# Store pieces of tile 3 and of the last tile in a pairwise bilinear kernel

## The diff under test

Only the lists of stores differ. Tile 3 is stored in five pieces in place of three. The last tile (tile 15) is stored in the usual three pieces in place of nine. The lists of tiles 0, 1 and 2 keep their content, and the computation is the same.

```diff
     STORES = [(5, 4, 15), (9, 0, 4), (10, 15, F - 1)]
-    LAST = [(2, 7, 12), (4, 5, 7), (4, 12, 14), (5, 4, 5), (5, 14, 15), (7, 2, 4), (9, 0, 2), (9, 15, 17), (10, 17, F - 1)]
-    FIRST = [(0, 8, 9), (0, 10, 11), (1, 7, 8), (1, 11, 12), (2, 9, 10)] + LAST[1:]
+    THIRD = [(2, 7, 12), (5, 4, 7), (5, 12, 15), (9, 0, 4), (10, 15, F - 1)]
+    SECOND = [(2, 7, 12), (4, 5, 7), (4, 12, 14), (5, 4, 5), (5, 14, 15), (7, 2, 4), (9, 0, 2), (9, 15, 17), (10, 17, F - 1)]
+    FIRST = [(0, 8, 9), (0, 10, 11), (1, 7, 8), (1, 11, 12), (2, 9, 10)] + SECOND[1:]
...
     def stores_of(t):
-        return FIRST if t == 0 else LAST if t in (1, 2, TILES - 1) else STORES
+        return FIRST if t == 0 else SECOND if t in (1, 2) else THIRD if t == 3 else STORES
```

## What the kernel has to compute

```python
r_x: (2048, 26, 32) fp32;  W: (325, 32, 32) fp32;  b: (325, 32) fp32
v_i, v_j = x[:, i_idx, :], x[:, j_idx, :]       # 325 pairs, i < j
t = jnp.einsum('bpd,ped->bpe', v_i, W) + b[None, :, :]
return t * v_j                                  # (2048, 325, 32) fp32
```

## The kernel as it stood

| | |
|---|---|
| Median of 3 runs | 254.87 us (254.53 to 255.18) |
| The profiled execution | 254.43 us, span in the profile 252.6 us |
| TensorE / GpSimd / VectorE / ScalarE busy | 83% / 73% / 68% / 57% |
| Transfers | 97.68 MB, mean 387 GB/s |
| Queue of the loads and stores | its packets took 93.7% of 16 engines' span |
| Stores of 2816, 1504 and 880 KB | 12 each, median 13.7, 13.7 and 15.6 us from issue to landing |

### One profiled run, no edit

One profiled execution on the slowest core, in us unless ns is written; L12 is line 12 of the kernel. 1 busy time (PEld: TensorE's weight loads), 2 busy tenths in 40 slices (PEclk: granted clock), 3 DMA queues, 4 the chain that ended last, 5 costly groups with the idle time before them and its releaser, 6 DMA issues.

```text
span 252.6 us, 3900 instructions
## 1 busy us (share of the span) xinstructions
PE 210.9 (83%) x1308; PEld 168.9 (67%) x1308; DVE 171.6 (68%) x329; ACT 143.0 (57%) x236; POOL 185.3 (73%) x163
## 2 busy tenths in 40 slices
PE   6676998989898989999999999998989898994000
PEld 2553776868686868787777777786868686873000
DVE  4899985768586776767685867676768586786000
ACT  3897284566666566565665747575665666451000
POOL 5047479899897979797979797979798897747000
PEclk9889599999999999999999999999999999999555
DMA  6999649999989999999999999999999999999981
GB/s 250 334 415 336 252 196 362 412 416 412 415 343 398 369 422 450 422 432 415 410 437 418 431 416 427 423 419 424 421 424 420 415 440 424 418 433 419 412 340 45
DMA packets 14615, 97.68 MB, mean 387 GB/s; under 512 B 2053, under 2 KB 2821, under 8 KB 10757
## 3 DMA queue, kind: packets, MB, share of 16 engines
q1 hardware_dynamic: 14325, 97.15, 93.7%
q10 hardware_dynamic: 272, 0.31, 0.4%
HBM read 12.18 MB, written 85.20 MB: 386 GB/s over the span
## 4 chain that ended last, share of the span: by engine, by line
PE 49%; POOL 18%; ACT 9%; issue 8%; DMA 4%; DVE 3%; SPq 1%; POOLq 1%
PE slot L447 23%; PE slot L439 18%; POOL out_sb L220 11%; PE turned L431 8%; POOL x_parts L210 7%; ACT t_sb L283 6%; DMA out_sb<-in_L_rec_W_dram 2%; ACT W_stack L256 2%; DMA b_sb<-in_L_rec_b_dram 2%; DVE W_stack L350 1%; DVE out_sb L360 1%; SPq L171 1%; ACT x_stack L275 1%; POOLq L99 1%; ACT x_parts L267 0%
## 5 line engine op out<-in xcount | busy, mean ns | idle before, releaser
L360 DVE TENSOR_TENSOR out_sb<-slot,x_sb 128x544 f32<-128x544 f32 (+18 forms) x306 | 153.2, 555 | 55.0 <-PE slot L447 52.0
L220 POOL TENSOR_TENSOR out_sb<-t_sb,x_sb 128x672 f32<-128x672 f32 (+2 forms) x94 | 120.3, 1304 | 33.3 <-ACT t_sb L283 33.3
L447 PE MATMUL slot<-W_stack,x_stack 128*128 128x512 f32 (+15 forms) x560 | 141.7, 364 | 3.2 <-DVE W_stack L350 3.2
L431 PE MATMUL turned<-ident_r,x_parts 128*128 128x128 f32 x400 | 107.6, 339 | 14.1 <-POOL x_parts L210 6.4
L439 PE MATMUL slot<-bias_rows,ones 128*128 128x512 bf16 x336 | 114.3, 389 | 1.0 <-DVE out_sb L360 0.9
L447 PEld LDWEIGHTS slot<-W_stack,x_stack 128*128 128x128 f32 x560 | 98.3, 195 | 15.8 <-issue 3.2
L431 PEld LDWEIGHTS turned<-ident_r,x_parts 128*128 128x128 f32 x400 | 78.8, 201 | 21.8 <-ACT x_stack L275 16.2
L275 ACT ACTIVATE x_stack<-turned 128x512 fp32r<-128x512 f32 (+1 forms) x112 | 59.9, 550 | 56.8 <-PE turned L431 56.8
L210 POOL TENSOR_TENSOR x_parts<-x_sb,x_parts 128x448 fp32r<-128x448 f32 (+2 forms) x60 | 64.3, 1083 | 12.6 <-ACT x_parts L267 12.6
L283 ACT ACTIVATE t_sb<-slot 128x1024 f32<-128x1024 f32 x47 | 48.2, 1025 | 24.8 <-PE slot L447 23.0
L439 PEld LDWEIGHTS slot<-bias_rows,ones 128*128 128x128 bf16 x336 | 32.0, 97 | 20.3 <-DVE out_sb L360 1.6
(11 more groups left out here) (12 smaller groups left out, 3.6 us busy)
## 6 DMA issues: line engine op xcount, KB each, us to landing
out_dram<-out_sb SPq DMA_DIRECT2D x12, 2816.0 KB, 13.7
out_dram<-out_sb SPq DMA_DIRECT2D x12, 1504.0 KB, 13.7
out_dram<-out_sb SPq DMA_DIRECT2D x12, 880.0 KB, 15.6
x_sb<-in_r_x_dram SPq DMA_DIRECT2D x16, 416.0 KB, 12.2
out_dram<-out_sb SPq DMA_DIRECT2D x3, 1280.0 KB, 7.9
out_dram<-out_sb SPq DMA_DIRECT2D x4, 784.0 KB, 6.5
out_dram<-out_sb SPq DMA_DIRECT2D x4, 720.0 KB, 6.7
out_dram<-out_sb SPq DMA_DIRECT2D x4, 624.0 KB, 7.8
```

What stands on the lines that cost most here:

```text
L220: last = nc.gpsimd.tensor_tensor(out_sb[t % 2][:, a:a + w], t_sb[n % 2][:, at:at + w], x_sb[t % RING][:, i + 1:F, :].rearrange("p f d -> p ...
L360: last = nc.vector.tensor_tensor(out_sb[t % 2][:, a:a + w], slot[(t * NU + u) % SLOTS][:, at:at + w], x_sb[t % RING][:, i + 1:F, :].rearra ...
L431: done = nc.tensor.matmul(turned[j % T_BANKS][:, at:at + P], x_parts[t % 2][:, i, :, :].rearrange("p r d -> p (r d)"), ident_r[:, :], star ...
L447: done = nc.tensor.matmul(slot[(t * NU + u) % SLOTS][:, a:z], x_stack[t % 2][:, place[i] * P:(place[i] + 1) * P], W_stack[:, unit_at[u] + ...
```

## Expected

The prediction took the kernel's end to be bound by its stores. From 254.9 us it took 0.5 for the hole at tile 3 and 0.4 for larger last-tile pieces, giving 254.0 us, range 252.9 to 255.1 us.

## On the chip

The edit hardly moved the run time (-0.24%).

The changed kernel takes 254.00 us (median of 15 runs, 253.03 to 254.61) beside 254.53 us of the kernel before in the same series (15 runs, 253.78 to 255.23). The ratio is 0.9976, with a 95% interval of 0.9966 to 0.9987: 0.6 us less, clear of noise and under 0.3%.

What follows compares the result with a forecast made beforehand.

Steps and rivals of the forecast that it cites:

- The end is bound by the stores, and sooner arithmetic buys nothing.: End of kernel: arithmetic done by about 232 us, transfers fully busy to 244.5 us; only transfer time or tail moves it.
- Filling the hole at tile 3 is worth 0.5 of its 1.39 us.: Tile 3: a first piece issued near 67 us fills the 1.39 us of mean idle time; 0.5 us counted.
- The reason that was given for discounting it: Tile 3: about two of sixteen engines still worked; if these also end late, they had little idle time to lose.
- Larger pieces drain the last tile 0.4 us faster.: Last tile: 5.3 MB may drain at 427 GB/s in place of 410, 12.5 us for 13.0; 0.4 us counted.
- The later first store of the last tile costs nothing, because the late engines have work queued.: Last tile: first store waits to about 229 us in place of 225; tile 14's last store took 17.9 us to land.
- The strongest way to the other side: Before tile 15's first store: queue 1.39 us shorter, engines run dry, tail 1 to 2 us late, 256.0 us; slower: 0.09.
- The sum, 254.0 us.: Whole kernel: 254.9 us less 0.5 for the hole and 0.4 for larger pieces gives 254.0 us.
- the hole's term: Tile 3: the 0.5 us counted from filling the 1.39 us hole in the transfers.
- the chance of 0.50 for more than 0.3%: Whole kernel: chance given to faster by over 0.3%, beside 0.41 for within 0.3% and 0.09 for slower.

## Review

### Why the prediction was right in its time and off in one term

The main cause of the measured 0.6 us is the last tile. Its nine stores became three, each of the sixteen transfer engines has 48 packets and six semaphore writes less for the same bytes, and the engine that finishes last, which has no gap in its packets there, gets through its share in 12.47 us in place of 12.88. With the last tile alone changed the kernel took 254.04 us beside 254.44 (ratio 0.9983, 0.9967 to 0.9998), which is most of it; with tile 3 alone changed it took 254.32 us beside the same 254.44 (0.9996, 0.9983 to 1.001), which can't be told from nothing. The remaining 0.2 us lies within these intervals.

- *The end is bound by the stores, and sooner arithmetic buys nothing.* The first half held. The arithmetic ends near 232 us in both kernels, and with the last tile's store held back until all its units were done the time still fell. Sooner arithmetic was not tried, and one sign speaks against the second half: of 52 runs of the kernel before, the five with a mean granted TensorE clock of 0.956 or more took 252.8 to 253.2 us, and the others had a median of 254.44. The profile of that kernel has a granted clock below 1.00 up to 35 us and again after the arithmetic, so the setup may be where those five gained; that was not looked at.
- *Filling the hole at tile 3 is worth 0.5 of its 1.39 us.* This is the step that failed. The hole was filled (a DMA share of 1.11 and 1.09 where it had been 0.50 and 0.11), and alone it gave 0.1 us, at most 0.4. The reason that was given for discounting it, that the late engines were still at work in the hole, pointed the right way and was not followed far enough. In the kernel before, the last engine at work in the hole ended its packets at 72.0 us of the span, and the rows of tile 3 began at 72.3, so an engine as late as that had 0.3 us to lose and not 1.39. Whether it is the engine that ends last was not shown. Part of the hole came back before tile 4 (a share of 0.40 from 84 to 85 us), and with that closed too the ratio stayed 0.9976. What the mean of the engines gained was mostly no gain for the end.
- *Larger pieces drain the last tile 0.4 us faster.* The size was right (0.4 us alone). The forecast took it from two rates, 427 and 410 GB/s. Afterwards the stretch from 232 to 244.5 us moves 412 GB/s at a share of 0.97, which is 425 at full share in place of 410. The steady state at 427 GB/s had a share of 1.02, or 419 at full share, so the rate per busy engine did rise to the steady one. What lies behind it is a cost per packet: by an estimate about 8 ns for each row and 9 ns for each semaphore write, 73 ns for a store on each engine. It carried over to other counts, with tile 3 untouched: one store took 0.6 us off for 0.58 by this estimate, and twenty put 0.9 us on for 0.80.
- *The later first store of the last tile costs nothing, because the late engines have work queued.* This held, and further than was claimed. One store for the whole last tile, issued at 232.1 us, left the transfers short (0.84 from 231 to 234 us) and the time still fell by 0.6 us.
- *The strongest way to the other side: the engines run dry before tile 15's first store, and the tail starts 1 to 2 us late.* It did not come about in the changed kernel, whose share from 231 to 234 us is 1.07. And with the single store, where most of the engines did run dry there, the end did not move with them.
- *The sum, 254.0 us.* It was the measured time, as a saving of 0.9 us from the 254.87 us known then. Beside the kernel before in the same series (254.53 us) the saving was 0.6 us: the hole's term was 0.4 too large, and the starting point lay 0.3 higher than the fuller series. That the time was hit so closely is luck in part, as the two errors cancelled, and the chance of 0.50 for more than 0.3% was too high.

The Trainium skill, *DMA: Bandwidth & Descriptors*, in its section "Why a DMA increments its semaphore by 16 and not by 1", says that the engines of one DMA finish independently and that the semaphore counts them. The traces agree: in the kernel before, the sixteen finish over 7.6 us, and the kernel ends with the last. The Trainium skill, *DMA: Bandwidth & Descriptors*, section "Where 436 GB/s comes from", works out 435.2 GB/s for the sixteen ports that the engines share. A sixteenth of it, an estimate from that figure, is 27.2 GB/s; here the packets of 41600 bytes ran at 27.0 GB/s each, and the steady state at 427 GB/s in sum.

### What to carry to other kernels

Where a kernel ends in a drain of its stores, look at the shape of the tail before counting idle time: a long stretch at a share of a few hundredths means that one engine of sixteen sets the end, and holes in the mean share, small ones that this engine works through, are worth nearly nothing. Then fine pieces in the last tile only cost packets; store it in as few and as wide rows as the backlog allows. Fine pieces should pay only where the last engine itself would run dry; no run here shows that case.

### What the runs showed of the hardware that was not expected

One transfer engine ends far behind the others: 7.6 us behind the first in the kernel before, with the next at 5.6, though every engine moves the same eight rows of each store. The packet records show why: its rows take about 5% longer. This is the kernel with tile 3 alone changed, where the last engine's packets can be followed back without a gap; the rows are those begun between 199 and 234 us of the span (medians, ns):

| Bytes of the row | engine that ends last | the other fifteen |
|---|---|---|
| 22528 | 882 (24 rows) | 836 |
| 12032 | 478 (20 rows) | 451 |
| 7040 | 278 (16 rows) | 267 |

The other kernels agree: with the last tile alone changed it is 876 to 836 ns, with the last tile in twenty stores 880 to 836. In the changed kernel the last engine to finish the 2816 KB store of a tile was 1.6 us behind the first at 118 us, 2.7 at 145 and 4.9 at 185 (the records' clock), 0.5 to 0.8 us more with each tile. From 233 us of the span on, where the arithmetic has ended, its rows take about the time of the others: 451 to 460 ns for the eight of 12032 bytes of tile 14. What makes this one engine slower while the arithmetic runs was not shown.

In the kernel before, the instruction queue's ten packets of 16 KB took 10.5 us in sum, 0.88 to 1.18 us each, beside 0.84 us for a row of 22 KB. They are not the reason in the stretch that could be followed: with tile 3 alone changed, the last engine's packets have none of them back to 198 us of the span, though one ran at 212.8, so that one ran on another engine. The queue of the kernel before:

```profile
q8 instruction: 10, 0.16, 0.3%
```

The issues themselves took longer where small stores stood behind a backlog. These lines give the shortest, median and longest of SyncE's store issues from 228 to 240 us in ns, of the kernel before and of the kernel after:

```profile
L182 SPq DMA_DIRECT2D out_dram<-out_sb x7: 532/1172/2271, 227.6 to 235.3; - x7
```

```profile
L183 SPq DMA_DIRECT2D out_dram<-out_sb x3: 332/333/1187, 229.5 to 232.7; - x3
```

The arithmetic of the kernel before ends near 232 us, and its last issue starts at 235.3. What holds an issue back was not tested.
